# Units of at most 128 rows in an expert stage: biases by layer, rows two units ahead, the table's load at the loop's head, and norms of the next attention in one piece

## The diff under test

In the units: the biases of a unit are copied in two parts, one for each layer, the first part of the next unit as soon as layer one's gelus of this one are through (for the first unit, ahead of the slots). GpSimd fetches the rows of unit u + 2 when those of u + 1 have been transposed, and so the table of units gets one more entry. ScalarE runs a gelu of one column at the loop's head, ahead of all waits, where the table's load then falls. In the second attention: VectorE's add of the third batch, its statistics and its Newton chain go ahead of the loop of ticks; for the fourth batch all three are done in tick 5, where before they were split over ticks 4 and 5.

```diff
@@ second attention, VectorE
             def sums(b, kind):
                 q = NTH[b, kind]
+                if kind == 0:
+                    dve.wait_ge(xa_ok, b + 1)
...
-                dve.wait_ge(xa_ok, b + 1)
-                sums(b, 0)
...
             add_rows(0)
+            sums(0, 0)
             norm_chain(0, 0)
             add_rows(1)
+            sums(1, 0)
             transposed_lo(0, th1_ok, tl1_ok)
             norm_chain(1, 0)
...
+            add_rows(2)
             dve.wait_ge(fb_ld, 32)
             q_lo(0)
             transposed_lo(1, th1_ok, tl1_ok)
+            sums(2, 0)
+            norm_chain(2, 0)
             dve.wait_ge(cap_ok, 2)
             for n in range(TICKS):
...
-                if r == 0 and b + 2 < B:
+                if r == 0 and 1 <= b < B - 2:
                     add_rows(b + 2)
-                if r == 1 and b + 2 < B:
+                    sums(b + 2, 0)
                     norm_chain(b + 2, 0)
@@ units, GpSimd
             units = unit_count(pool)
+
+            block, _ = unit_word(pool, 1)
+            pool.wait_ge(ut_done, 1)
+            pool.dma_start(xu[:], xs[bass.ds(block * P, P), :]).then_inc(ux_ld, 16)
             with pool.Fori(0, units) as u:
-                block, place = unit_word(pool, u)
+                _, place = unit_word(pool, u)
+                after_next, _ = unit_word(pool, u + 2)
                 e = unit_expert(pool, u)
 
                 pool.wait_ge(uy_used, u + 1)
                 pool.dma_start(b3e[:], io["b3"][:, bass.ds(e * D, D)]).then_inc(ub3_ld, 16)
-                after_next, _ = unit_word(pool, u + 1)
-                pool.wait_ge(ut_done, u + 1)
+
+                pool.wait_ge(ut_done, u + 2)
                 pool.dma_start(xu[:], xs[bass.ds(after_next * P, P), :]).then_inc(ux_ld, 16)
                 pool.wait_ge(uy_used, u + 2)
+
+                pool.wait_ge(ux_ld, 16 * u + 48)
@@ units, ScalarE
             with act.Fori(0, units) as u:
-                act.wait_ge(ube_ok, u + 1)
+                nc.scalar.activation(warm[:, 1:2], warm[:, 0:1], ACT.Gelu)
                 for m in range(BL):
+                    if m == 0:
+                        act.wait_ge(ube_ok, 2 * u + 1)
+                    if m == M1:
+                        act.wait_ge(ube_ok, 2 * u + 2)
                     act.wait_ge(uhb_done, u * BL + BL + m + 1)
@@ units, VectorE
+            def unit_biases(e, layer, used):
+                dve.wait_ge(ugelu_ok, used)
+                r = (slice(0, M1), slice(M1, BL))[layer]
+                nc.vector.tensor_copy(beu[:, r], b12[:, bass.ds(e * BL + r.start, r.stop - r.start)]).then_inc(ube_ok, 1)
+
+
+            dve.wait_ge(yu_st, 16)
+            unit_biases(unit_expert(dve, 0), 0, RING)
             with dve.Fori(0, E0) as e:
...
-            dve.wait_ge(yu_st, 16)
             total, units = dve.value_load(meta[0:1, E0 + 1:E0 + 2], min_val=1, max_val=SLOTS0), unit_count(dve)
             with dve.Fori(0, units) as u:
-                e = unit_expert(dve, u)
-
-                dve.wait_ge(ugelu_ok, u * BL + RING)
-                nc.vector.tensor_copy(beu[:], b12[:, bass.ds(e * BL, BL)]).then_inc(ube_ok, 1)
+                unit_biases(unit_expert(dve, u), 1, u * BL + RING)
+
+                unit_biases(unit_expert(dve, u + 1), 0, u * BL + M1 + RING)
                 dve.wait_ge(ub3_ld, 16 * u + 16)
```

More of the change, by code:

```diff
@@ L1497, in experts_phase @@
             ("r_blocks", E0), ("r_half", E0), ("r_first", E0 + 1), ("r_upto", E0 + 1), ("r_wordu", E0)))
-        mine, theirs, wordf = sb("r_mine", [P, E0 + 1, E0]), sb("r_theirs", [P, E0 + 1, E0]), sb("r_wordf", [P, E0 + 1])
-        words, whose = (sb(n, [1, E0 + 1], I32) for n in ("r_words", "r_whose"))
+        mine, theirs, wordf = sb("r_mine", [P, E0 + 2, E0]), sb("r_theirs", [P, E0 + 2, E0]), sb("r_wordf", [P, E0 + 2])
+        words, whose = (sb(n, [1, E0 + 2], I32) for n in ("r_words", "r_whose"))
         result_at = sb("r_result", [1, SLOTS0 + 2], I32)
@@ L1821, in _ @@
                                                 op0=ALU.mult, op1=ALU.add))
-            link(nc.vector.tensor_tensor(mine[:], count[:, 0:E0 + 1, None].to_broadcast([P, E0 + 1, E0]),
-                                         upto[:, None, 0:E0].to_broadcast([P, E0 + 1, E0]), ALU.is_equal))
-            link(nc.vector.tensor_tensor(mine[:], mine[:], half[:, None, :].to_broadcast([P, E0 + 1, E0]), ALU.mult))
+            link(nc.vector.tensor_tensor(mine[:], count[:, 0:E0 + 2, None].to_broadcast([P, E0 + 2, E0]),
+                                         upto[:, None, 0:E0].to_broadcast([P, E0 + 2, E0]), ALU.is_equal))
+            link(nc.vector.tensor_tensor(mine[:], mine[:], half[:, None, :].to_broadcast([P, E0 + 2, E0]), ALU.mult))
             for of_e, table in ((word_u[:], words), (count[:, 0:E0], whose)):
-                link(nc.vector.tensor_tensor(theirs[:], mine[:], of_e[:, None, :].to_broadcast([P, E0 + 1, E0]), ALU.mult))
+                link(nc.vector.tensor_tensor(theirs[:], mine[:], of_e[:, None, :].to_broadcast([P, E0 + 2, E0]), ALU.mult))
                 link(nc.vector.tensor_reduce(wordf[:], theirs[:], AX.X, ALU.add))
```

## The computation

```python
x = x + tanh(g_xattn[0]) * L0_xattn(layernorm(x), ctx, ctx, ...)   # sigmoid attention, 64 keys a batch
x = x + tanh(g_ffn[0])   * L0_ffn(layernorm(x), ...)               # 8 experts, one a row
x = x + tanh(g_xattn[1]) * L1_xattn(layernorm(x), ctx, ctx, mask, ...)  # softmax attention, 16 heads
x = x + tanh(g_ffn[1])   * L1_ffn(layernorm(x), ...)               # 2 experts and a shared one

# L0_ffn: the expert of a row is the argmax of its router logits
for e in range(8):
    h = gelu(x @ W1[e] + b1[e], approximate=False)   # 256 -> 1024
    h = gelu(h @ W2[e] + b2[e], approximate=False)   # 1024 -> 512
    y = h @ W3[e] + b3[e]                            # 512 -> 256
    out = out + expert_mask[:, e:e + 1] * y
```

## Baseline

| what | before |
|---|---|
| median of 3 executions (range) | 790.95 us (789.13 to 792.21) |
| the profiled execution, its span | 795.5 us, 793.9 us |
| busy in the span: PE, DVE, ACT, POOL | 643.7, 454.7, 307.5, 228.4 us |
| 320 to 340 us: PE, ACT, DVE busy; PEclk; DMA | 15.36, 5.92, 0.60 us; 0.90; 256 GB/s |
| 340 to 360 us | 16.25, 5.74, 0.60 us; 0.84; 203 GB/s |
| 360 to 380 us | 16.25, 6.48, 0.60 us; 1.00; 151 GB/s |
| 420 to 440 us | 10.76, 8.50, 17.54 us; 0.71; 0 GB/s |
| DMA by slices of 19.8 us, from 317.6 us on | 230, 195, 189 GB/s |

### Its profile

One profiled execution on the slowest core, in us unless ns is written; L12 is line 12 of the kernel. 1 busy time (PEld: TensorE's weight loads), 2 busy tenths in 40 slices (PEclk: granted clock), 3 DMA queues, 4 the chain that ended last, 5 costly groups with the idle time before them and its releaser, 6 DMA issues. The chain is left out here.

```text
span 793.9 us, 14350 instructions
## 1 busy us (share of the span) xinstructions
PE 643.7 (81%) x4685; PEld 585.7 (74%) x4686; DVE 454.7 (57%) x1167; ACT 307.5 (39%) x533; POOL 228.4 (29%) x351
## 2 busy tenths in 40 slices
PE   3798943999999996788554757778997799999997
PEld 3566632989998996777443535558996689999997
DVE  5845555774447543000378888666657575565566
ACT  7544312552336333323453442444333323343331
POOL 7531443010001001000374854645003601011053
PEclk9999965999999999989777888788998999999999
DMA  7999316751006811655130010000006301011124
GB/s 267 417 417 410 112 41 218 249 181 51 19 20 218 311 59 40 230 195 189 49 123 9 2 53 1 1 0 1 2 1 258 107 15 53 28 53 41 38 71 155
DMA packets 23943, 93.38 MB, mean 118 GB/s; under 512 B 5073, under 2 KB 9426, under 8 KB 17922
## 3 DMA queue, kind: packets, MB, share of 16 engines
q1 hardware_dynamic: 16946, 72.28, 24.5%
q0 software_dynamic: 6960, 20.64, 8.4%
HBM read 54.37 MB, written 44.83 MB: 125 GB/s over the span
## 5 line engine op out<-in xcount | busy, mean ns | idle before, releaser
L2116 ACT ACTIVATE vz<-psum,fb 128x256 f32<-128x256 f32 x112 | 52.4, 475 | 107.5 <-PE psum L52 107.1
L1665 ACT ACTIVATE e_h<-psum,e_be 128x256 f32<-128x256 f32 x96 | 44.8, 474 | 98.2 <-PE psum L52 76.5
L1748 DVE CAST e_h_hi<-e_h 128x256 fp32r<-128x256 f32 x96 | 28.4, 295 | 67.1 <-ACT e_h L1665 66.9
L50 PE MATMUL psum<-e_h_hi,e_w_hi 128*128 128x256 f32 x192 | 54.6, 284 | 0.0
L52 PE MATMUL psum<-e_h_hi,e_w_lo 128*128 128x256 f32 x192 | 53.9, 281 | 0.0
L51 PE MATMUL psum<-e_h_lo,e_w_hi 128*128 128x256 f32 x192 | 53.9, 281 | 0.0
L2165 DVE TENSOR_TENSOR f_h_lo<-vz,f_h_hi 128x256 fp32r<-128x256 f32 x112 | 47.7, 426 | 4.0 <-DVE f_h_hi L2163 0.2
L822 POOL TENSOR_TENSOR s_sc<-s_sc,s_top 128x1024 f32<-128x1024 f32 x16 | 31.4, 1963 | 45.3 <-DVE s_top L992 45.3
L2163 DVE CAST f_h_hi<-vz 128x256 fp32r<-128x256 f32 x112 | 33.9, 303 | 15.9 <-ACT vz L2116 11.3
L1750 DVE TENSOR_TENSOR e_h_lo<-e_h,e_h_hi 128x256 fp32r<-128x256 f32 x96 | 40.9, 426 | 3.3
L50 PE MATMUL psum<-kz_hi,s_qT_hi 128*128 128x256 f32 (+1 forms) x80 | 30.6, 382 | 13.4 <-DVE s_sc L986 10.7
(11 more groups left out here) (468 smaller groups left out, 2307.2 us busy)
## 6 DMA issues: line engine op xcount, KB each, us to landing
xs<-zeros SPq DMA_DIRECT2D x18, 1024.0 KB
e_w_raw<-in_W SPq DMA_DIRECT2D x17, 1024.0 KB, 5.1
ys<-zeros SPq DMA_DIRECT2D x6, 1024.0 KB
ys<-x_norm POOLq DMA_DIRECT2D x19, 256.0 KB, 2.5
x_norm<-in_W SPq DMA_DIRECT2D x4, 1024.0 KB, 5.3
e_w_raw<-in_W SPq DMA_DIRECT2D x7, 512.0 KB, 5.1
f_w_lo<-fw SPq DMA_DIRECT2D x6, 512.0 KB
x_norm<-xs POOLq DMA_DIRECT2D x10, 256.0 KB, 3.1
```

What stands on the lines that cost most here:

```text
L50: nc.tensor.matmul(out, wh, xh, start=start, stop=False)
L1665: nc.scalar.activation(h32[:, m % RING], ps[:, HIDDEN_BANKS[m % RING], 0:SLOT], ACT.Gelu, bias=be[:, m:m + 1]).then_inc(gelu_ok, 1)
L1748: nc.vector.tensor_copy(h_hi[:, m], h32[:, m % RING]).then_inc(hh_ok, 1)
L2116: nc.scalar.activation(h32[:, m % RING], ps[:, HIDDEN_BANKS[m % RING], 0:SLOT], ACT.Relu, bias=b1[:, f * MH + m:f * MH + m + 1]).then_inc( ...
```

## A guess before measuring

The prediction took a chain through all engines to set the end of the four expert units, with VectorE nearly full at the second attention's head. It summed 790.95 - 4.4 - 16.1 = 770.4 us, predicting 770.5, 8 in 10 between 764 and 779.

## Timing with the edit

Run time went down by 3.1%.

| what | before | after |
|---|---|---|
| median (range) | 790.16 us (789.13 to 792.21, one more execution than above) | 767.25 us (761.98 to 768.64) |
| ratio, 95% interval | | 0.9692 (0.9656 to 0.9728) |
| profiled execution, its span | 795.5 us, 793.9 us | 767.26 us, 765.8 us |

The account below looks back on a forecast made before the run.

Parts of the forecast that it names:

- The first unit's start: First expert unit, layer one: early biases and table load start its gelus at 311.2 us instead of 315.6, saving 4.4 us.
- The units after it: First gelu of unit one to last of unit four: 51.4 us instead of 67.5, saving 16.1 us, all of it counting.
- The second attention: Its head: later first tick, aggregation and chain against ScalarE's ended 6.62 us wait; counted 0, plus or minus 3 us.
- The rival that the weights bound the units: Expert units: 3.67 MB of weights each at 195 GB/s take 18.8 us a unit, so 785 us; no separate chance given.

## Afterwards

### Why the prediction was right

**Main cause.** The change gained 24.3 us (ratio 0.9692, 0.9656 to 0.9728), most of it in the four units of 128 rows: from the first unit's copy of its rows to the next stage's first ScalarE instruction went from 76.5 to 55.9 us, and with only the units changed the kernel gained 21.9 us. It is the fetch of rows two units ahead that opens this gain. That stretch took, with the second attention changed throughout:

| | rows one unit ahead | rows two units ahead |
|---|---|---|
| biases and table as before | 77.3 us | 63.8 us |
| biases by layer, table at the loop's head | 85.7 us | 55.9 us |

Each is one trace; two more traces with the units as in the upper left and the lower right cell gave 76.5 and 55.8 us. So the fetch alone is worth 13.4 us, biases and table alone lose 8.4, and beside the fetch they gain 7.9. Biases and table were never run apart, so their shares are open. Their parts don't add: without early rows, a shorter layer one only ends earlier in front of the same wait, and in doing so it starts the load of the next unit's 1 MB of weights ahead of the 128 KB of rows. The rows then landed 7.0 and 7.6 us after their issue, instead of 2.7 to 3.4 in the kernel before, TensorE stood 8.4 and 8.8 us, the granted clock fell to 0.50 (1.2 of 2.4 GHz), and the 64 matmuls of layer two took 9.1 to 9.9 us in units two to four, where they take 7.3 in every unit with the whole change (9.9, 8.6 and 7.3 before). With that load held back until the rows were there, the stretch was 76.2 us, about what it was with neither part. The Trainium skill (DMA: Bandwidth & Descriptors, Issuing engines are not separate DMA queues) says that transfers started by different engines run on the same 16 DMA engines and interleave; this case agrees, 2.7 us alone and 6.95 beside the weights.

**The first unit's start.** The prediction took 4.4 us off it, a bias wait of 4.39 us that would be gone. Right: from the row copy to the first gelu it is 6.1 us before and 1.9 after, 4.2 us. A part is given back within layer one, which follows TensorE's wait of 3.29 us for the row copy in both kernels. Nearly all of its 32 matmuls now run at half the clock (granted clock 0.50 from 312 to 318 us), and they take 6.49 us, with gelus 0.85 us apart; before, the first 16 took 2.05 us and the other 16, behind the bias wait, 3.44. Layer two thus starts 2.8 us sooner by the same measure.

**The units after it.** Four units of 11.6 us with gaps of 1.6 us were to take 51.4 us from the first gelu to the last, instead of 67.5. Measured: 365.11 - 314.10 = 51.0. The sum came out because it was taken from a whole unit whose rows were there in time: it left out the wait for rows, and the slow layer two behind it, without pricing either. That it came out to 0.4 us is partly luck, since its parts are off both ways: the first unit's gelus took 13.0 us, with layer one at half the clock, the other three 10.9 each at the full clock, and the gaps 1.8. Nor is a gap the table's load and the step into the loop: the load of 1.28 us lies under TensorE's layer three, and the first gelu waits for TensorE. What the sum didn't show is which part earns it: the prediction speaks of the bias waits and the table first and of the rows last, while the runs give the rows the larger part, and a loss to the others alone.

**The second attention.** It was counted as 0, plus or minus 3, because VectorE does the same work in sum. This term came out too small: with the attention alone changed the kernel gained 5.2 us (2.7 to 7.7, so the lower end is within the 3), and the full change gained 2.4 us more than that of the units alone. The work is the same, but not its duration. Before, three of the chain's 128x4 operations took 1.74, 0.97 and 0.97 us in tick 1, beside GpSimd's products; ahead of the ticks, with no such product running, each takes 0.16, which saves VectorE 3.2 us. The Trainium skill (SBUF — State Buffer, Who interferes with whom) says that a VectorE instruction with two inputs in SBUF contends with a GpSimd instruction that reads SBUF, and that the ports they share are an exclusive lock; the trace agrees, since each of the three ends with a GpSimd product.

But this saving is not where the gain shows. The first exponential comes later, as the prediction feared, 44.3 to 46.0 us after the stage's start in the five traces with the change of the attention, and 39.5 in the two without; the fourth comes at 58.5 to 60.2 us with it and at 58.6 and 58.7 without, so up to there nothing is gained. The gain shows at the fourth batch, whose add, statistics and chain now run in one piece in tick 4, where the chain had stood behind tick 5's other vector work. ScalarE's wait of 5.78 us for it is gone, and the scaling of that batch starts 70.2 to 71.9 us after the stage's start instead of 75.2 and 75.7. The whole attention stretch took 187.2 to 192.8 us with the change and 193.3 and 194.2 without; the 192.8 is from the run with the attention alone, so that its trace shows only 0.5 us of its gain here. The move of the fourth batch was not run without that of the third, and how much of the gain it makes is not shown.

**The rival that the weights bound the units** at 195 GB/s, 785 us, didn't come: that rate was one of a stage that waited. After the change two units moved 316 and 323 GB/s. But the DMA engines' share was 0.93 and 0.98 there, so little is left in that direction.

### What to carry to other kernels

In a loop that hands work from engine to engine, ask of each wait what stands behind it: removing a wait in front of a second one may gain nothing, and here it lost 8.4 us, because the earlier end of a step started a large transfer ahead of a small one that was on the path. Fetch the small, urgent operand early, or hold the large one back behind it, before you shorten the steps around it. A sum taken from one undisturbed round of the loop gave the total well here; which part of a change earns it needs runs with one part undone.

### What the runs showed of the hardware that was not expected

- A fetch of 128 KB took 2.6 to 2.7 us from issue to use in the last unit, which loads no further weights, and where the weights' load was held back, and 6.95 and 7.57 us behind a 1 MB load that had been issued 1.0 to 1.3 us sooner by another engine.
- A VectorE operation on 128x4 elements, 0.16 us by itself, took up to 1.74 us beside a GpSimd product of 128x1024 elements that was already running, and ended with it.
- A table load cost 1.28 us and no more: in the second unit after the change it ran from 327.12 us, right behind a gelu that ended at 327.11, and the next gelu began 0.02 us after the load's end.
